# One chunk of routing moved to an earlier boundary, and expert rows gathered two groups ahead

### Which function is being tuned?

```python
edge_index = jnp.stack([src, dst])
x = x + gnn(layernorm(x), edge_index, Wp, a_src, a_trg, Wskip, bias)
xt = layernorm(x)
...
logits = xt @ Wr + br
top_p, top_idx = jax.lax.top_k(softmax(logits), 2)
weights = top_p / top_p.sum(axis=-1, keepdims=True)
xn = layernorm(xt)
xe = xn[None] * ln_g[:, None, :] + ln_b[:, None, :]
h = gelu(einsum('end,edh->enh', xe, W1) + b1[:, None, :])
y = einsum('enh,ehd->end', h, W2) + b2[:, None, :]
out = (weights[:, :, None] * take(y, top_idx)).sum(axis=1)
x = x + out
```

### What was edited?

Chunk 8's ranks, choice, places and lists are worked at the end of chunk 8's own boundary, and no longer inside chunk 9's. In the tail the second norm of chunk 9 stands ahead of its choice, and SP stores a chunk's normed rows before its lists. In the expert stage GpSimd issues the gather of group g+2 after the scatter in iteration g, where it issued that of g+1 ahead of the scatter; gather 1 stands before the first weight load, and one more group of the list is loaded and gathered at the end.

```diff
 # TensorE, edge stage
-                else:
+                elif c < CHUNKS - 1:
                     ranks_of(c - 1)
                     list_of(c - 1)
                     pe.wait_ge(list_ready, c)
                 logits_of(c)
+                if c == CHUNKS - 2:
+                    ranks_of(c)
+                    list_of(c)
+                    pe.wait_ge(list_ready, c + 1)
 # VectorE, edge stage
+                one_before = 0 < c < CHUNKS - 1
                 attention(c)
-                if c:
+                if one_before:
                     choose(c - 1)
                 residual(c)
-                if c:
+                if one_before:
                     places(c - 1)
                 first_deviation(c)
-                if c:
+                if one_before:
                     second_norm(c - 1)
                     write_lists(c - 1)
                 dve.wait_ge(var2_ready, c + 1)
                 first_norm(c)
                 second_deviation(c)
+                if c == CHUNKS - 2:
+                    second_norm(c)
+                    choose(c)
+                    places(c)
+                    write_lists(c)
+            second_norm(CHUNKS - 1)
             choose(CHUNKS - 1)
             places(CHUNKS - 1)
-            second_norm(CHUNKS - 1)
             write_lists(CHUNKS - 1)
 # SP, send_lists(c)
+                sp.wait_ge(xn_ready, C * (c + 1))
+                if c:
+                    sp.wait_ge(xn_stored, 16 * len(NODE_PARTS) * c)
+                for part in NODE_PARTS:
+                    sp.dma_start(chunk(normed, c)[part], xn[b][part]).then_inc(xn_stored, 16)
                 sp.wait_ge(list_ready, c + 1)
...
                                  lists[b][e * WINDOWS:(e + 1) * WINDOWS]).then_inc(list_sent, 16)
-                sp.wait_ge(xn_ready, C * (c + 1))
-                if c:
-                    sp.wait_ge(xn_stored, 16 * len(NODE_PARTS) * c)
-                for part in NODE_PARTS:
-                    sp.dma_start(chunk(normed, c)[part], xn[b][part]).then_inc(xn_stored, 16)
 # SP, expert stage
                 load_order(end, 0)
+                load_order(sp.snap(end + 1), 0)
 # GpSimd, expert stage
                 with pool.Fori(first, end) as g:
-                    gather(pool.snap(g + 1))
                     scatter(g)
+                    gather(pool.snap(g + 2))
                 return end
 
             gather(0)
+            gather(1)
             load(1)
...
                 pool.wait_ge(stored[h], end * 16 + 16)
+                pool.wait_ge(row_loaded[h], end * 16 + 32)
```

### What did one profiled run look like?

One profiled execution on the slowest core, in us unless ns is written; L12 is line 12 of the kernel. 1 busy time (PEld: TensorE's weight loads), 2 busy tenths in 40 slices (PEclk: granted clock), 3 DMA queues, 4 the chain that ended last, 5 costly groups with the idle time before them and its releaser, 6 DMA issues. The chain is left out here.

```text
span 3080.8 us, 45868 instructions
## 1 busy us (share of the span) xinstructions
PE 2054.7 (67%) x12634; PEld 1764.9 (57%) x12635; DVE 1909.5 (62%) x5050; ACT 877.6 (28%) x2255; POOL 1771.6 (58%) x1833
## 2 busy tenths in 40 slices
PE   3865666666666657566666665766548898899980
PEld 2744444544454445454455554555448898899980
DVE  7556666666675567675668576776645555555645
ACT  1321122121132223222223232322224444444530
POOL 1036777777777777777777777777323233333320
PEclk7977788788888878878788877776769999999995
DMA  1543444444444444444545454445332122212118
GB/s 55 165 123 96 109 108 108 109 107 109 108 123 108 109 121 109 114 125 108 131 109 131 109 131 123 122 126 131 76 111 65 49 59 64 64 50 60 43 38 249
DMA packets 193874, 320.06 MB, mean 104 GB/s; under 512 B 79093, under 2 KB 125754, under 8 KB 193808
## 3 DMA queue, kind: packets, MB, share of 16 engines
q0 software_dynamic: 90256, 255.49, 30.3%
q1 hardware_dynamic: 93972, 55.20, 7.2%
q10 hardware_dynamic: 9580, 8.64, 0.9%
HBM read 278.09 MB, written 40.27 MB: 103 GB/s over the span
## 5 line engine op out<-in xcount | busy, mean ns | idle before, releaser
L794 POOL DMA_INDIRECT rows_all<-proj_table,idx x1568 | 1510.3, 963 | 670.1 <-issue 665.2
L843 PE MATMUL banks<-weighed,onehot 128*128 128x264 f32 x3136 | 1028.0, 484 | 604.0 <-DVE weighed L969 603.8
L843 PEld LDWEIGHTS banks<-weighed,onehot 128*128 128x128 f32 x3136 | 704.1, 236 | 763.0 <-issue 630.1
L1284 ACT ACTIVATE banks<-score,neg_bound 128x32 f32<-128x32 f32 x392 | 114.1, 291 | 1321.9 <-DVE score L962 1321.8
L969 DVE TENSOR_TENSOR weighed<-rows_all,banks 128x1024 f32<-128x1024 f32 x392 | 474.2, 1210 | 0.9 <-ACT banks L1284 0.9
L959 DVE TENSOR_TENSOR raw_score<-rows_all,target 128x32 f32<-128x32 f32 x392 | 74.8, 191 | 577.8 <-DMA rows_all<-proj_table,idx 553.8
L1547 ACT ACTIVATE hid<-banks,params 128x256 f32<-128x256 f32 x416 | 197.6, 477 | 346.7 <-PE banks L1502 346.7
L935 DVE TENSOR_TENSOR onehot<-banks,key_tab 128x512 f32<-128x512 f32 x397 | 270.5, 682 | 0.0
L1596 DVE TENSOR_TENSOR hidl<-hid,hidh 128x256 fp32r<-128x256 f32 x416 | 169.8, 424 | 155.6 <-ACT hidh L1541 155.1
L1502 PE MATMUL banks<-f_xth,w1h 128*128 128x256 f32 x832 | 239.1, 287 | 17.4 <-ACT hid L1547 11.8
L1651 POOL DMA_INDIRECT xrow<-normed_rows,comes_from x106 | 109.3, 1031 | 240.3 <-PE banks L1490 130.1
(11 more groups left out here) (285 smaller groups left out, 2928.0 us busy)
## 6 DMA issues: line engine op xcount, KB each, us to landing
rows_all<-proj_table,idx POOLq DMA_INDIRECT x1568
rows_all<-in_L_ffn_W_dram POOLq DMA_DIRECT2D x14, 1024.0 KB, 6.7
c_y<-results_by_token SPq DMA_DIRECT2D x10, 1120.0 KB
proj_table<-trow SPq DMA_DIRECT2D x10, 577.5 KB
xin<-in_x_dram SPq DMA_DIRECT2D x10, 560.0 KB
skip_rows<-srow SPq DMA_DIRECT2D x10, 560.0 KB
r_skin<-skip_rows SPq DMA_DIRECT2D x10, 560.0 KB
r_xin<-in_x_dram SPq DMA_DIRECT2D x10, 560.0 KB
```

The source lines that it names most:

```text
L794: nc.gpsimd.indirect_dma_start(rows[u][:, i, :], None, table, bass.IndirectOffsetOnAxis(ap=idx[pair][:, col:col + 1], axis=0)).then_inc(ga ...
L843: mm = nc.tensor.matmul(acc_bank[u // 2 % 2][:, 0:ROW], onehot[u][:, i, :], weighed[:, k * SET + i, :], start=(u % 2 == 0 and i == 0), sto ...
L1284: nc.scalar.activation(factor[u % 2], score[k][:], ACT.Exp, bias=m["neg_bound"][:]).then_inc(factor_ready[k], 1)
```

### How long did it take before?

| what | us |
|---|---|
| median of three executions | 3078.05 (3075.85 to 3078.27) |
| the profiled execution's own time | 3082.42 |
| its span | 3080.8 |
| PE busy | 2054.7 (67%) |
| DVE busy | 1909.5 (62%) |
| POOL busy | 1771.6 (58%) |
| L794, POOL, one gather of the edge stage, x1568 | 0.963 each, 1510.3 |
| L1651, POOL, one gather of the expert stage, x106 | 1.031 each, 109.3 |
| L1665, POOL, one scatter of the expert stage, x106 | 1.009 each, 106.9 |
| POOL L1643 (weight loads) waiting for DVE w2l L1577 | 78.3 in 5 waits |

### What did the forecast say?

Expert stage bound by TensorE, which waits for gathered rows where experts begin (61.4 us in six waits). From 3078: 31 gained at five boundaries, 1 lost at expert 0, 0.6 net lost in routing: 3048.6, about 3048 us, range 3036 to 3061.

### What happened to the run time?

About level: a run takes 0.47% less time than it did.

The changed kernel took 3062.09 us (median of four, 3061.10 to 3063.59) against 3076.95 us (median of four, 3075.62 to 3078.27): 14.9 us less, a ratio of 0.9953 with a 95% interval of 0.9937 to 0.9969. The profiled execution of before was 5.5 us above its median, so the two spans, 3080.8 and 3060.8, differ by 20.0 us. Of this, 5.2 us lie ahead of chunk eight's boundary (which begins at 2116.75 before and at 2111.51 after), and the medians do not show them.

The account below looks back on a forecast made before the run.

Parts of the forecast that it names:

- the gathers of expert rows two groups ahead: Expert stage: the gather TensorE waits for is issued an expert earlier, 31 us gained over five boundaries, about 1 lost at expert 0.
- expert 0: Start of the expert stage: the second gather delays first weight load and split some 7 us, eating that boundary's gain; 1 us lost.
- the routing of chunk eight moved to its own boundary: Edge stage: the tail of routing gains 10.4 us, the GpSimd stall costs 11 us; worth nothing.
- what the saved idle time is worth: Expert boundaries: next group's inputs ready near 2384.1, against 2390.3; 6.2 us at each of five, 31 us.
- The next limit: Start of an expert: the scatter, starting 2.6 us earlier near 2377.3, with 3.2 us to VectorE's copy, then 2.7 us of normalizing.
- The stall of GpSimd's ring: Chunk eight's boundary, stretched to about 43 us: GpSimd's ring of eight 5 us steps runs out and stalls 11 us.
- The tail: End of routing, without chunk eight's work: first norm of chunk nine 9.4 us earlier, second norm's move 1 us; 10.4 us gained.
- the earlier first norm: Tail of routing: the first norm of chunk nine, no longer behind chunk eight's list, could start some 9.4 us earlier.
- the rest: Tail of routing: the second norm moves into the 6.01 us wait for the logits and takes the row store out, 1 us.

### Why was the prediction right in direction and wrong in size?

The forecast was 3048 us (3036 to 3061); 3062.1 came. It had the gathers of expert rows two groups ahead worth 30 us, 31 at five expert boundaries less 1 at expert 0, and the routing of chunk eight moved to its own boundary worth nothing (10.4 gained, 11 paid). Measured by stretch, the expert stage gave 12 us and the moved routing 3.

**The step that failed: what the saved idle time is worth.** The forecast had VectorE's inputs for the next group ready 6.2 us earlier at the start of each of five experts and counted all of it, with that group at its usual 11.95 us. This is the main cause of the smaller gain: TensorE still idles there long enough to lose its full clock, and now restarts slowly in a group that the forecast took at full speed. A boundary is here the time from the last result of one expert to the first of the next. The boundaries did fall, from 27.1 to 21.6 us on average over the five, 27.5 us in all. But the group behind each then took 14.38 us in place of 11.95, and five times 2.43 is 12.2 us given back; at expert 0 it was 2.0 more (13.93 against 11.95). In the trace TensorE sits idle for 7.6 us; in the last 4.2 us of that the granted clock is 0.50 and in the group's first 4.0 us it is 0.50 too, which is 1.2 in place of 2.4 GHz. With 50 matmuls that no one reads put into that idle time at each of the five experts and at expert 0, the clock stayed at 1.00, the boundaries kept their 21.6 us, the groups behind them took 12.34 us, and the kernel took 3050.06 us, 12.0 us less than the changed kernel (10.6 with each against the kernel before on its own chip).

The kernel before also idled at half clock, but there the second matrix product stood behind the idle time: at expert 1 it ran at a mean clock of 0.77 inside the boundary, and the next group at 1.00. The change moved that product ahead of the idle time, where it runs at full clock, and so left the slow start to the next group. The length of a stretch times the share of the clock that is missing in it gives what a slow restart costs: 2.0 us at expert 1 in the kernel before (8.6 us at 0.77) and 2.8 in the changed one (8.0 us at 0.65), in all 11.0 us in the five delayed products of the kernel before, 11.6 in the five groups of the changed one. That cost stayed, and what was gained is idle time: TensorE's five waits sum to 53.4 us before and 37.4 after. The forecast's 6.2 us took the slow product out of the sum, with some 2.2 us of clock in it, and put no slow restart in. The clock's 14.2 us are nearly as much as the forecast was off by; the other misses nearly cancel. The forecast read the row of TensorE's wait and not the granted clock around it.

The Trainium skill (TensorE: Matmul & The Clock Gate, What's actually happening) says that TensorE's clock has just two levels, with recent activity deciding between them. The trace agrees: 0.50 and 1.00 in stretches that lie wholly on one side of a switch. By that rule a wait that ends at the lower level is charged once for its length and again in whatever TensorE does next; that was the step to take here.

**The next limit was named rightly, its size a little wrong.** The forecast said that the first scatter at the start of an expert, which GpSimd issues behind the weight loads and VectorE waits for, would be the next limit, issued 2.6 us earlier and with 3.2 us from issue to VectorE's copy. It was issued 5.5 us after the first load, in place of 8.0, but took 4.9 us to the copy. The forecast had the inputs ready near 2384.1, by terms that come to 2383.2 as written (2377.3, 3.2 and 2.7 of normalizing); from VectorE's first copy to TensorE's use it is 3.6 us in the kernel before, which gives the 2384.1, so the 0.9 is a slip of the wording and not of the sum. Earlier issue behind the same loads meant a longer stay: 10.4 us after the loads' start in the changed kernel, 11.2 before. In the kernel before, the first gather stood in that place, and it too had some 5 us from issue (2377.28) to TensorE's use (2382.41). With loads of an eighth of the bytes the scatter took 2.5 us, and a boundary 20.3 us in place of 21.6, so the traffic is worth 1.3 us of each. With the scatter issued ahead of the loads a boundary took 14.2 us, the group behind it 11.95, and the kernel 3006.82 us.

The Trainium skill (DMA: Bandwidth & Descriptors, Two DMAs through the same engine are not ordered) says that within one queue of one DMA engine descriptors start in order, though a later one may be done before an earlier one has written. The scatter and the loads share GpSimd's queue, and the 4.9 us that became 2.5 with smaller loads agree with it; whether another queue would have spared the scatter no run here shows.

**Expert 0.** The forecast had the second gather delay the first weight load and cost 1 us net. It did delay it: TensorE's wait for ScalarE at that place grew from 3.9 to 11.8 us. The first group's result came 1.5 us later, about as forecast, and the clock's 2.0 us on the next group make it 3.4.

**The moved routing** held roughly in both terms. The stall of GpSimd's ring was put at 11 us and was 8.3; chunk eight's longer boundary cost 8.8 us. The tail was put at 10.4 us and gave 11.6, of which 9.4 us are the earlier first norm, exactly as forecast, and 2.2 the rest, put at 1. With this part alone the kernel took 3072.19 us against 3076.59, a ratio of 0.9987 (0.9977 to 0.9997). The gathers two ahead alone took 3064.51 us, 0.9962 (0.9948 to 0.9977).

In sum, the forecast's 29.4 us less the clock's 14.2, less 3.5 at the boundaries, less 0.5 at expert 0, plus 3.4 of the routing gives 14.6; 14.9 was measured.

### What carries over to other kernels?

When an idle time is cut but stays long enough for the clock to fall, the slow restart stays too, and falls on whatever TensorE does next: keep it in the sum (here 2.3 us at each of five places, behind 7.2 to 7.7 us of idle). Taking an operation out from behind a burst of loads only moves the wait to the next operation in that queue, so try to put the small ones that others wait for ahead of the burst (here the scatter ahead of the weight loads: 55 us more than the change itself gave; without the gathers two ahead it was not run). Where the idle time can't be removed, filling it with matmuls that no one reads is worth a try (11 to 12 us here).

### What did the runs show of the hardware that was not expected?

- After 7.6 us of idle TensorE issued its matmuls 0.21 us apart for some 5 us and 0.12 us apart from then on; the whole group lost 2.8 us there. With a gap of only 1.5 us behind the extra matmuls it did not slow down at all.
- An indirect DMA issued 5.5 us after 2 MB of loads of the same queue let VectorE go on 4.9 us after its own issue, and 2.5 us after it when the same instructions moved an eighth of the bytes.
